# Offset attention: a new order of the turn, and probabilities repacked on ACT before the value matmuls

### What does this kernel compute?

```python
def _L1_attn_ref(x, ...):              # 8 heads of 16, x: (64, 125, 128), after a layer norm
    q, k, v = split(x @ W_qkv + b_qkv)
    j = pos[None, :] - deltas[:, None];  valid = j >= 0      # deltas: 0..32, 48, 64, 96
    kg = k[:, :, jc];  vg = v[:, :, jc]
    km = kg * (1.0 + scale_embed)[None, None, :, None, :]
    scores = einsum('bhnd,bhond->bhon', q, km) / sqrt(HD) + eff_pb.T[None, :, :, None]
    attn = softmax(where(valid[None, None], scores, -inf), axis=2)
    out = einsum('bhon,bhond->bhnd', attn, vg) * if_gain[None, :, None, None]
    return out_flat * sigmoid(x @ W_gate + b_gate) @ W_out + b_out

def _L1_ffn_ref(x, ...):               # top-1 of 8 experts
    scores = softmax(xf @ Wg + bg);  top_s, top_i = top_k(scores, 1)
    out = relu(xf @ W1[e] + b1[e]) @ W2[e] + b2[e]  of the chosen expert e, times top_s
```

### Which lines change?

The order of calls in the turns of PE, ACT and DVE is a new one. The two buffers for the dense matrices become one, and a new ACT step, `pack`, copies each sequence's eight matrices into a new tile `matrices` with the columns of a head contiguous; the value matmuls read that. In the dispatch, the tile of rows and the slots have 128 partitions in place of 125: the three more rows of every scatter hold the empty row and go to slots of their own behind the others.

```diff
-        self.slot_rows = self.dram("slot_rows", [NTILES * TILE, ROW])
+        self.slot_rows = self.dram("slot_rows", [NTILES * TILE + (128 - L) * B, ROW])
...
-        dense = [sb(f"oa_dense{p}", [L, L, BH]) for p in range(2)]
+        dense = sb("oa_dense", [L, L, BH])
+        matrices = sb("oa_matrices", [L, GB, NH, L])
...
-                    T.wait_alone(sp, dense_in[p], 64 * w)
+                    T.wait_alone(sp, dense_in, 64 * (g - 1))
...
-                if at_least(g, 2):
-                    T.wait_alone(sp, pv_done, 2 * (g - 1))
+                if at_least(g, 1):
+                    T.wait_alone(sp, packed, GB * g)
                 for m in range(0, L, 32):
                     e = min(m + 32, L)
-                    sp.dma_start(dense[p][m:e, m:L, :], T.diagonals[p][PAD + m:PAD + e, m:L]).then_inc(dense_in[p], 16)
+                    sp.dma_start(dense[m:e, m:L, :], T.diagonals[p][PAD + m:PAD + e, m:L]).then_inc(dense_in, 16)
...
-            pool.memset(dense[1][:], 0.0).then_inc(cleared, 1)
+            pool.memset(dense[:], 0.0).then_inc(cleared, 1)
...
-                        if SLOT[u] == 1 and below(g, NG - 2):
+                        if SLOT[u] == NPOOL - 1 and below(g, NG - 2):
...
-            pool.memset(dense[0][:], 0.0).then_inc(first_cleared, 1)
...
             def values(g, p, w, i):
                 if i == 0:
-                    T.wait_alone(pe, dense_in[p], 64 * (w + 1))
                     T.wait_alone(pe, v_kept, 2 * (g + 1))
                     T.wait_alone(pe, k_kept, min(g + 4, NG) if isinstance(g, int) else g + 4)
                 else:
                     T.wait_alone(pe, raw_kept, 2 * g + 1)
                 for j in range(2):
+                    b = 2 * i + j
+                    T.wait_alone(pe, packed, GB * g + b + 1)
                     for half in range(2):
-                        b = 2 * i + j
                         for q in range(4):
                             h = 4 * half + q
                             last = pe.matmul(p_zk[32 * q:32 * q + 32, 2 * j + half, :], v_ones[p][:, b, h, :],
-                                             dense[p][:, :, b * NH + h], start=True, stop=True)
+                                             matrices[:, b, h, :], start=True, stop=True)
...
                     values_gate(g - 1, 1 - p, 0)
+                    turn_scores(g - 1, 0)
+                    turn_scores(g - 1, 1)
+                    values_gate(g - 1, 1 - p, 1)
                 if here(g):
                     sums(g, p, 0)
-                if here(g - 1):
-                    values_gate(g - 1, 1 - p, 1)
                 if here(g + 1):
                     z_transposes(g + 1, 1 - p)
+                if here(g - 1):
+                    turn_scores(g - 1, 2)
+                    turn_scores(g - 1, 3)
                 if here(g):
                     sums(g, p, 1)
                 if here(g + 1):
                     keys(g + 1, 1 - p)
                 if here(g):
                     sums(g, p, 2)
+                if here(g - 3):
+                    gated_transposes(g - 3)
+                if here(g):
                     sums(g, p, 3)
-                if here(g - 1):
-                    turn_scores(g - 1, 0)
-                    turn_scores(g - 1, 1)
+                if here(g - 3):
+                    project_out(g - 3)
+                if here(g - 2):
+                    values(g - 2, p, w - 1, 0)
+                    turn_sums(g - 2, 0)
                 if here(g):
                     sums(g, p, 4)
                 if here(g + 1):
                     queries(g + 1, 1 - p)
-                if here(g - 3):
-                    gated_transposes(g - 3)
-                if here(g - 1):
-                    turn_scores(g - 1, 2)
-                    turn_scores(g - 1, 3)
                 if here(g - 2):
-                    values(g - 2, p, w - 1, 0)
+                    values(g - 2, p, w - 1, 1)
+                    turn_sums(g - 2, 1)
                 if here(g):
                     sums(g, p, 5)
-                if here(g - 3):
-                    project_out(g - 3)
-                if here(g - 2):
-                    turn_sums(g - 2, 0)
-                    values(g - 2, p, w - 1, 1)
-                if here(g):
                     sums(g, p, 6)
-                if here(g - 2):
-                    turn_sums(g - 2, 1)
-                if here(g):
                     sums(g, p, 7)
-                if here(g):
                     sums(g, p, 8)
...
+            def pack(g, b):
+                act.wait_ge(dense_in, 64 * (g + 1))
+                if at_least(g, 1):
+                    act.wait_ge(pv_done, 2 * (g - 1) + 1 + b // 2)
+                act.copy(matrices[:, b], dense[:, :, b * NH:(b + 1) * NH].rearrange("m n h -> m h n")
+                         ).then_inc(packed, 1)
...
                     keep_zT(g + 1, 1 - p)
+                if here(g - 1):
+                    exponential(g - 1, 1 - p, 0)
+                    exponential(g - 1, 1 - p, 1)
+                if here(g + 1):
                     keep_k(g + 1, 1 - p)
-                    keep_q(g + 1, 1 - p)
+                if here(g - 1):
+                    exponential(g - 1, 1 - p, 2)
+                    exponential(g - 1, 1 - p, 3)
+                if here(g - 2):
+                    pack(g - 2, 0)
+                    pack(g - 2, 1)
                 if here(g - 3):
                     keep_gatedT(g - 3)
-                if here(g - 1):
-                    for b in range(GB):
-                        exponential(g - 1, 1 - p, b)
                 if here(g - 2):
+                    pack(g - 2, 2)
+                    pack(g - 2, 3)
                     keep_raw(g - 2, 0)
+                if here(g + 1):
+                    keep_q(g + 1, 1 - p)
+                if here(g - 2):
                     keep_raw(g - 2, 1)
...
             def turn(g, p, w):
+                if here(g - 1):
+                    add_bias(g - 1, 1 - p, 1)
+                    add_bias(g - 1, 1 - p, 2)
                 if here(g):
                     products_of(g, p, DVE_UNITS[0])
-                if here(g + 2):
-                    moments(g + 2)
-                if here(g - 1):
-                    add_bias(g - 1, 1 - p, 1)
-                if here(g):
-                    products_of(g, p, DVE_UNITS[1])
-                if here(g - 4):
-                    add_to_h(g - 4)
-                if here(g - 1):
-                    add_bias(g - 1, 1 - p, 2)
-                if here(g):
-                    products_of(g, p, DVE_UNITS[2])
-                    products_of(g, p, DVE_UNITS[3])
                 if here(g - 1):
                     less_maximum(g - 1, 1 - p, 0, w - 1 + p)
                     less_maximum(g - 1, 1 - p, 1, w - 1 + p)
                 if here(g):
-                    add_bias(g, p, 0)
+                    products_of(g, p, DVE_UNITS[1])
                 if here(g - 1):
                     less_maximum(g - 1, 1 - p, 2, w - 1 + p)
                     less_maximum(g - 1, 1 - p, 3, w - 1 + p)
+                if here(g - 4):
+                    add_to_h(g - 4)
+                if here(g):
+                    products_of(g, p, DVE_UNITS[2])
+                if here(g + 2):
+                    moments(g + 2)
+                if here(g):
+                    products_of(g, p, DVE_UNITS[3])
+                    add_bias(g, p, 0)
                 if here(g - 2):
                     divide_and_gate(g - 2, p, 0)
                     divide_and_gate(g - 2, p, 1)
...
-        rows = sb("di_rows", [L, B, ROW])
+        rows = sb("di_rows", [128, B, ROW])
...
-        slot = sb("di_slot", [L, B], I32)
+        slot = sb("di_slot", [128, B], I32)
...
+            sp.dma_start(rows[L:128], over(empty[0:128 - L, :], B)).then_inc(padded, 16)
...
+            pool.iota(slot[:], pattern=[[1, B]], base=NTILES * TILE - L * B, channel_multiplier=B).then_inc(slot_set, 1)
...
             for b in range(B):
                 pool.indirect_dma_start(out=T.slot_rows,
                                         out_offset=bass.IndirectOffsetOnAxis(ap=slot[:, b:b + 1], axis=0),
```

More of the change, by code:

```diff
@@ L1707, in stage_offset_attention @@
         zero_rows = sem("oa_zero_rows")
-        first_cleared = sem("oa_first_cleared")
         stats_done = sem("oa_stats_done")
@@ L1734, in stage_offset_attention @@
         skewed = [sem(f"oa_skewed{p}") for p in range(2)]
-        dense_in = [sem(f"oa_dense_in{p}") for p in range(2)]
+        dense_in = sem("oa_dense_in")
+        packed = sem("oa_packed")
         pv_done = sem("oa_pv_done")
@@ L1758, in _ @@
             sp.wait_ge(cleared, 2)
-            sp.wait_ge(first_cleared, 1)
             def along_diagonals(g, p, w):
@@ L1989, in turn @@
                     queries(g + 1, 1 - p)
-                if here(g - 3):
-                    gated_transposes(g - 3)
-                if here(g - 1):
-                    turn_scores(g - 1, 2)
-                    turn_scores(g - 1, 3)
```

(36 more changed lines are left out.)

### What does the profiler show before the change?

One profiled execution on the slowest core, in us unless ns is written; L12 is line 12 of the kernel. 1 busy time (PEld: TensorE's weight loads), 2 busy tenths in 40 slices (PEclk: granted clock), 3 DMA queues, 4 the chain that ended last, 5 costly groups with the idle time before them and its releaser, 6 DMA issues. The chain is left out here.

```text
span 1753.1 us, 29376 instructions
## 1 busy us (share of the span) xinstructions
PE 1160.1 (66%) x8325; PEld 755.3 (43%) x8325; DVE 878.5 (50%) x2281; ACT 541.0 (31%) x1310; POOL 927.5 (53%) x830
## 2 busy tenths in 40 slices
PE   5379999998721118657147898988986660048886
PEld 4346666665211105445113454544443460037775
DVE  5746666665967962111145556565662470013432
ACT  2246666665100113212012222323221230024443
POOL 4844433331400467777659786776870227734443
PEclk9879999999655558878668999999998555579998
DMA  2120000000610003333342334343344473323221
GB/s 68 32 99 1 1 0 0 0 0 1 166 33 0 6 25 78 66 66 49 44 83 44 65 65 77 52 75 55 71 82 78 132 225 83 81 78 88 81 85 31
DMA packets 172486, 103.79 MB, mean 59 GB/s; under 512 B 104262, under 2 KB 165074, under 8 KB 171281
## 3 DMA queue, kind: packets, MB, share of 16 engines
q1 hardware_dynamic: 148578, 81.67, 20.6%
q0 software_dynamic: 22016, 21.10, 6.1%
q10 hardware_dynamic: 1839, 0.36, 0.1%
HBM read 53.95 MB, written 50.21 MB: 59 GB/s over the span
## 5 line engine op out<-in xcount | busy, mean ns | idle before, releaser
L1828 POOL TENSOR_TENSOR oa_prod_pool<-oa_q,oa_k 128x1680 f32<-128x1680 f32 (+7 forms) x128 | 297.5, 2358 | 17.1 <-PE oa_p_sc L1902 7.9
L665 ACT ACTIVATE at_probs<-at_p_s,at_neg_top 125x125 f32<-125x125 f32 x512 | 145.8, 373 | 116.7 <-DVE at_neg_top L739 116.6
L739 DVE TENSOR_REDUCE at_neg_top<-at_p_s 125x4 f32<-125x500 f32 x128 | 86.8, 678 | 114.8 <-PE at_p_s L541 114.0
L2652 POOL DMA_INDIRECT out_dram<-tp_result,tp_token x80 | 81.5, 1019 | 118.1 <-DVE tp_result L2745 105.9
L541 PE MATMUL at_p_s<-at_k_heads,at_q 128*125 128x500 f32 x256 | 134.0, 604 | 3.3 <-POOL at_k_heads L474 3.3
L2169 DVE TENSOR_TENSOR oa_prod_dve<-oa_p_q,oa_k 128x1728 f32<-128x1728 f32 (+1 forms) x64 | 126.7, 2002 | 12.9 <-ACT oa_k L2075 8.5
L1438 POOL DMA_INDIRECT h_rows<-ec_y,ec_rows_out x64 | 100.9, 1576 | 24.3 <-issue 23.2
L1931 PE MATMUL oa_p_zk<-oa_dense,oa_v_ones 125*32 125x125 f32 x1024 | 91.9, 529 | 30.3 <-DMA oa_dense<-diagonals 30.3
L2713 ACT ACTIVATE tp_hidden<-tp_p_hidden,tp_now 128x256 f32<-128x256 f32 x160 | 70.9, 475 | 99.0 <-PE tp_p_hidden L2677 98.9
L550 PEld LDWEIGHTS at_p_st<-ident,at_probs 125*125 125x125 f32 x512 | 75.6, 188 | 59.0 <-issue 58.3
L2425 POOL DMA_INDIRECT slot_rows<-di_rows,di_slot x64 | 76.3, 1192 | 43.8 <-issue 43.8
(11 more groups left out here) (343 smaller groups left out, 2665.0 us busy)
## 6 DMA issues: line engine op xcount, KB each, us to landing
slot_rows<-di_empty SPq DMA_DIRECT2D x1, 10320.0 KB, 38.5
tp_rows<-slot_rows SPq DMA_DIRECT2D x40, 258.0 KB, 2.7
diagonals<-oa_probs SPq DMA_DIRECT2D x16, 515.6 KB
oa_dense<-diagonals SPq DMA_DIRECT2D x16, 500.0 KB
oa_dense<-diagonals SPq DMA_DIRECT2D x16, 372.0 KB
experts<-in_m_pack_dram SPq DMA_DIRECT2D x1, 4112.0 KB, 46.2
ec_w<-in_e_w_dram SPq DMA_DIRECT2D x16, 256.0 KB, 3.4
diagonals<-at_zeros SPq DMA_DIRECT2D x2, 1953.1 KB
```

The costliest lines, as they stand in the source:

```text
L665: last = act.activation(probs[half][:, j, :], p_s[half][0:L, j * L:(j + 1) * L], ACT.Exp, bias=neg_top[:, b, h:h + 1], scale=-1.0)
L739: dve.tensor_reduce(neg_top[:, b, half * HALF:(half + 1) * HALF], p_s[half][0:L, 0:HALF * L].rearrange("n (h m) -> n h m", h=HALF), AX_X, ...
L1828: last = pool.tensor_tensor(prod_pool[SLOT[u]][:, a:e, :, lo:L], query_window(q_sb[p], e - a, lo), key_window(p, e - a, first, lo), ALU.mult)
L2652: pool.indirect_dma_start(out=T.out_rows, out_offset=bass.IndirectOffsetOnAxis(ap=token[a][:, s:s + 1], axis=0), in_=result[a][:, s, :], i ...
```

### What were the times without the change?

| | before |
|---|---|
| time, median of 3 | 1750.73 us (1750.25 to 1752.45) |
| profiled execution: time | 1754.83 us |
| profiled execution: span | 1753.1 us |
| granted PE clock, mean | 0.817 |
| PE busy | 1160.1 us (66%) |
| POOL busy | 927.5 us (53%) |
| DVE busy | 878.5 us (50%) |
| ACT busy | 541.0 us (31%) |
| DMA queue 1 (hardware), packets and MB | 148578, 81.67 |
| DMA queue 0 (software), packets and MB | 22016, 21.10 |

### Did it help?

Faster: a run takes 0.63% less time than it did.

| | before | after |
|---|---|---|
| time, median | 1751.08 us (1750.25 to 1752.45) | 1740.82 us (1737.19 to 1741.56) |
| ratio, 95% interval | | 0.9937, 0.9919 to 0.9954 |
| profiled execution: time, span | 1754.83, 1753.1 us | 1737.19, 1735.5 us |
| PE busy | 1160.1 us | 1123.9 us |
| ACT busy | 541.0 us | 656.6 us |

The kernel became 10 us faster, where 54 had been forecast. The profiled execution was the fastest of the four, so its span shows a little more gain than the medians do.

The account below looks back on a forecast made before the run. PE, busy 87% of the steady stretch, was taken to bind the attention turn. From 1750.7 us, attention -38 over about 14 turns and dispatch -17 gave 1696; predicted 1697 us, 8 times in 10 within 1672 to 1728.

Parts of the forecast that it names:

- the sentence on the packs: ACT in the attention turn: four packs of 1000 elements at about 1.2 us each, 4.8 us more, off the path.
- off the path: ACT, busy about 13 us of a turn with the packs, would not lengthen the attention turn.
- the sum of the turn: Attention turn: 28.6 - 2.8 (bias wait) - 1.9 (value matmuls) + 2.0 (waits for ACT) = 25.9 us.
- The case written for a slower outcome: Strided packs of 3 us hold back POOL's products; turn +2 us (+28), dispatch -17, ending at 1762 us; chance slower 0.06.
- adding the bias first: DVE's new order in the attention turn: most of PE's idle of 2.8 us a turn before a chunk's first sums goes.
- Two waits near 1 us for the turned sums: PE in the attention turn: turned sums straight behind each half of the values wait for ACT's copy, +2.0 us a turn.
- The price forecast for a contiguous value matmul: PE in the attention turn: 60 ns in place of 90 for 125 columns, saving 1.9 us a turn.
- Forecast -17 us: Dispatch: 64 scatters of 128 rows in place of 125, 1.28 us apart in place of 1.55.
- DMA engines left idle by 125 rows: Dispatch: DMA share at a flat 0.30, as if only part of the engines carried the 125 rows.
- The turn of 28.6 us: Attention's repeating turn per group of four sequences, taken as 7 turns, 448 value matmuls, in 200 us.

Follow-up runs that it names:

- the change with packs of 0.41 us: The changed kernel with each pack copying one head's columns, 125 elements in place of 1000, the other heads reading ones: 1681.58 us, ratio 0.9594.

### Why was the prediction wrong?

**Outcome and main cause.** The forecast was 1697 us, within 1672 to 1728; measured were 1740.8 us, 10 us faster than before. The main cause of the small gain is the length of the packs. A pack of 1000 elements takes ACT 1.96 us, because it reads them with a stride of 128 bytes. ACT works its instructions in order, and behind the packs stand copies that PE waits for. With the source of the packs contiguous and nothing else changed, a pack takes 1.03 us and the kernel 1689.8 us: 51 us are due to that one stride. The change took the stride away from PE and gave it to ACT.

**The step that failed** was the sentence on the packs: "about 1.2 us each" by a copy of 500 elements in 577 ns, busy "about 13 us of a turn, off the path". The size was wrong: the packs took 1.96 us. The 577 ns belong to contiguous elements and the packs are strided; the same prediction had just charged PE for that stride. "Off the path", which put the packs at nothing in the sum of the turn, was wrong at this size: a share of busy time does not tell whether an engine has slack where it is waited for. In one turn of the timeline ACT has no idle time from the copy of the keys to the first raw copy, and PE waits 1.9 us for the gated rows (ACT's copy that the output projection reads) and 2.3 us for that raw copy (the value sums that PE transposes next). The case written for a slower outcome had packs of 3 us on the path, through ACT's copy of the queries to POOL; the packs did reach the path, but through the gated rows and the raw copy to PE. POOL did wait for the query copy, 51 us in 200, yet PE waited for no product of POOL.

**What a slow pack adds to a turn** can be read from nine whole turns of each kernel (means in us a turn; "PE busy" covers the same matmuls in every row, but for their stride):

| kernel | turn | PE idle | PE busy | granted clock |
|---|---|---|---|---|
| before | 27.7 | 3.2 | 24.5 | 0.94 |
| the change, packs of 1.96 us | 27.3 | 6.0 | 21.3 | 0.94 |
| new order, no packs, strided matmuls | 27.1 | 3.7 | 23.4 | 1.00 |
| the change with packs of 1.03 us | 23.9 | 4.0 | 19.8 | 1.00 |
| the change with packs of 0.41 us | 23.9 | 3.7 | 20.2 | 0.98 |

From packs of 1.03 us to packs of 1.96 a turn grows by 3.5 us. PE's waits make 2.0 of it, and the lower clock behind those waits 1.5: in one turn four transposes took 1.19 us in place of 0.67, and the sums behind them 1.88 in place of 1.04. The nine turns hold 31 of the 51 us; the rest lies in the turns ahead of them and behind them.

**The order.** That adding the bias first would take away PE's wait of 2.8 us a turn was right: 19.3 us of waits in 200 us went to none. Two waits near 1 us for the turned sums came, as forecast (1.2 and 0.9 us in the runs with short packs or none). Two things were not in the sum. The clock came back with the wait: in a turn of the kernel before, behind a wait of 3.2 us for the bias, four matmuls that took 1.03 us elsewhere in the turn took 1.91, at a granted clock of 0.59 over 4.2 us. For the same matmuls PE was busy 23.4 us a turn with the new order alone and 24.5 before. And PE now waits 1.2 us a turn for DVE's product and 0.4 us for DVE ahead of the transposes of the gated rows. The new order with no packs and the strided reads gains 15 us over the dispatch alone (1738.4 to 1723.1), of which the nine turns hold 5; most of the rest comes at the end of the stage, for a reason that is not traced. With the packs in the old order the kernel took 1798.5 us, 58 us more than with the new one, so packs of this length are bearable only with the new order.

**The stride on PE.** The price forecast for a contiguous value matmul, 60 ns in place of 90, was too high: it measured 42 ns with the change, part of it at the lower clock, and 35 to 38 in the runs with shorter packs or with none, which is about the proportion by columns. The mechanism was right. From the new order with strided matmuls to the change with packs of 1.03 us PE is busy 3.6 us a turn less, where 1.9 had been forecast. The Trainium skill, page "Advanced Engine Details and Errata", section "Memory Cachelines", says that SBUF has lines of 16 bytes and that reads which touch another line each time pay a penalty, for no engine in particular. The runs agree for both engines: 90 against 35 to 38 ns on PE, 1.96 against 1.03 us on ACT. The section gives no size.

**The dispatch.** Forecast -17 us; with the scatters of 128 rows alone the kernel took 1738.4 us, -13 by the ratio of 0.9926 (0.991 to 0.9943). The spacing of the scatters fell as forecast, 1.55 to 1.27 us, and 2.1 us were given back before the next stage's first load. That DMA engines left idle by 125 rows were the reason is not shown: with 128 rows their share is still 0.29. In both kernels POOL starts a scatter about 0.3 us behind the end of the last; what became shorter is its own instruction, 1.19 to 0.96 us.

**The sum with short packs** comes out near the forecast, in part by luck: 1689.8 us measured with packs of 1.03 us, where 1697 had been forecast with 1.2. The attention gained 49 us there (1738.4 to 1689.8), where 38 had been forecast, and the dispatch 13 in place of 17. In the turn, the 2.0 us of waits for ACT were nearly right (2.4), the cheaper matmuls and the clock were worth 1.7 and 1.1 us more than the sum had, and 1.6 us of waits for DVE were not in it. The turn of 28.6 us it starts from was too long as well, since a window of 200 us cuts turns at its ends; nine whole turns give 27.7. That changes no term of the saving.

**What stays open.** Why a pack costs a steady turn nothing between 0.41 and 1.03 us is read from the waits (the gated rows are then there in time, or within 0.7 us); where between 1.03 and 1.96 us the cost sets in was not measured. The same packs on another engine, or at another place in ACT's order, were not tried.

### What carries over to other kernels?

A repack moves the cost of a stride to whoever does it, so price it by a row with the same stride, never by a contiguous copy of like size; where no row has that stride, carry both prices through the sum. Before calling an in-order engine's new work off the path, lay it into one turn of its timeline and ask which copies behind it are waited for, and by how much they may slip. Take the length of a turn from whole turns, and look whether the clock is low behind a wait before pricing the wait by its length alone. A new order and a new step that needs it should be judged apart: here the order gained 15 us, and the step, in its strided form, gave 18 back.

### What did the runs show of the hardware that was not expected?

- ACT's copy of 125 x 1000 float32 within SBUF: 1.03 us contiguous, 1.96 us with a source stride of 128 bytes. Its exps over 288 elements in runs of 8 took 0.44 us in the same kernels.
- PE's matmuls of 125 columns into 32 of the array's columns: 90 ns each with a stride of 128 bytes, 35 to 38 ns contiguous. In turns at the full clock 32 of them took 2.88 us strided and 1.06 us contiguous, 2.7 times.
- A scatter of 128 rows is cheaper for POOL than one of 125: 0.96 against 1.19 us of its instruction, and 2.5 against 3.8 us to landing. The packets of the software queue fell from 22016 to 16896, by 80 for each of the 64 scatters, though each carries three rows more.
- After 11 us with PE busy for 5.4 of them, the granted clock stood at 0.50 for the next 3.2 us. Over nine turns, to the 2.0 us a turn that the slow packs added to PE's waits, the matmuls at the lower clock added 1.5. It goes the other way too: with the bias wait of 2.9 us a turn gone, the same matmuls took 1.1 us a turn less.
